# GpSimd takes half of the last three product layers, and gathers move between its products

## The edit

In a tile's last steps GpSimd now gathers pair 5 after product 6, pair 6 after product 7 and pair 7 after the odd product, where all three came after the odd product. In tile 1 it makes one feature's product less in step 6, and VectorE one more. In layer 2 of the tiles below 6, VectorE scales by 13 sums and ScalarE by three. In the last three layers GpSimd scales the whole second half (eight outputs, in two pieces of four), VectorE only the first half; VectorE then sums the eight outputs of the second half, ScalarE the eight of the first. For tile 7 the scaled outputs and the copy of P lie in slots of `prod`, a place of their own for each layer. At the end TensorE sums `z0` before it turns P, two of VectorE's sums of tile 6 stand between `copy_z0_part` and `copy_z0`, and two more after the first scaling of tile 7. ScalarE's sums are reordered, and ten of TensorE's idle-time products (`keep_busy`) stand in place of seventeen.

```diff
 POOL_G_FIRST = [0] * STEPS
 POOL_G = [[0, 0, 1, 1, 1, 1, 2, 2], [0, 0, 1, 1, 1, 1, 2, 2]]
+POOL_G_SECOND = [0, 0, 1, 1, 1, 1, 1, 2]
 POOL_G_LAST = [0, 1, 2, 3, 3, 3, 3, 3]
-GATHERED_AT = [[], [], [0], [1, 2], [3], [4], [], [5, 6, 7]]
+GATHERED_AT = [[], [], [0], [1, 2], [3], [4], [5], [6]]
+GATHERED_LAST = [7]
 N_DVE = STEPS
...
 SHARED = 6
-POOL_O = 5
+POOL_PIECE = F // 4
 SPLIT = 3
-DVE_Z = 14
+DVE_Z = [14, 13]
 def pool_features(t, parity):
     if isinstance(t, int) and t in (0, TILES - 1):
         return POOL_G_LAST if t else POOL_G_FIRST
+    if isinstance(t, int) and t == 1:
+        return POOL_G_SECOND
     return POOL_G[parity]
...
             if is_last(t):
-                return 4 * t + 3 * (layer - 1) + (3 if half else 2 if i >= F // 4 else 1)
+                return 4 * t - 1 + 2 * (layer - 1) + (2 if i >= F // 4 else 1)
             return 4 * t + 2 * (layer - 1) + half + 1
+        def sums_done(t, layer):
+            if is_last(t):
+                return 4 * t + layer - 1
+            return 4 * t + 2 * layer - (1 if pooled(t, layer) else 0)
         def pooled(t, layer):
...
                 return (late_banks[2], late_banks[0], acc[0], acc[1])[c][:, 0:P]
             return mlp_bank(t)[:, c * P:(c + 1) * P]
+        def y_of(t, layer):
+            if is_last(t):
+                flat = prod[:, 16 * (layer - 1):16 * layer, :].rearrange("p s e -> p (s e)")
+                return flat.rearrange("p (h c o e) -> p h c o e", h=2, c=F // 4, o=F // 2)
+            return y[:, :, :, :, :]
         def chunks(t, n, c):
             return n * t + (c + 1 if is_last(t) else n)
+        def p_of(t):
+            if is_last(t):
+                flat = prod[:, SLOT[5]:SLOT[5] + 2, :].rearrange("p s e -> p (s e)")
+                return flat.rearrange("p (c l o i) -> p c l o i", c=F // 4, l=2, o=F)
+            return p_sb[:, :, :, :, :]
         block = ctx.enter_context(nc.Block())
...
                 pool.tensor_tensor(odd[:, :, :], by_pair[:, :, 0, :], by_pair[:, :, 1, :],
                                    ALU.mult).then_inc(odd_mult, 1)
+            def gather_next(t, parity, g):
+                if is_first(t):
+                    pool.wait_ge(turned, g + 1)
+                gather(1 - parity, g)
             def tile(t, parity):
                 for j in range(STEPS):
                     if j == 2 and exists(t + 1):
...
                         pool.wait_ge(idx_loaded[1 - parity], loads(t + 1, 1 - parity))
                     if pool_features(t, parity)[j]:
                         multiply(t, parity, j)
-                    if j == STEPS - 1 and not is_first(t):
-                        multiply_odd(t, parity)
                     if exists(t + 1):
                         for g in GATHERED_AT[j]:
-                            if is_first(t):
-                                pool.wait_ge(turned, g + 1)
-                            gather(1 - parity, g)
+                            gather_next(t, parity, g)
+                if not is_first(t):
+                    multiply_odd(t, parity)
+                if exists(t + 1):
+                    for g in GATHERED_LAST:
+                        gather_next(t, parity, g)
                 if is_first(t):
                     multiply_odd(t, parity)
...
                     pool.wait_ge(z0_ready, t + 1)
                 else:
-                    pool.wait_ge(y_summed, 4 * t + 2)
-                pool.wait_ge(y_shared, 2 * late_count(t) + layer - 1)
-                a = p_sb[:, :, layer - 1, F - POOL_O:F, :].rearrange("p c o i -> p c (o i)")
-                b = h[:, parity, (layer - 1) * F:layer * F]
-                out_ = y[:, 1, :, F // 2 - POOL_O:F // 2, :].rearrange("p c o (i g) -> p c (o i) g", g=F)
-                pool.tensor_tensor(out_, a.unsqueeze(3).to_broadcast([P, F // 4, POOL_O * 4, F]),
-                                   b.unsqueeze(1).unsqueeze(1).to_broadcast([P, F // 4, POOL_O * 4, F]),
-                                   ALU.mult).then_inc(y_pooled, 1)
+                    pool.wait_ge(y_summed, sums_done(t, 1))
+                    pool.wait_ge(y_shared, 2 * late_count(t) + 1)
+                for i in range(0, F // 2, POOL_PIECE):
+                    o = F // 2 + i
+                    a = p_of(t)[:, :, layer - 1, o:o + POOL_PIECE, :].rearrange("p c o i -> p c (o i)")
+                    b = h[:, parity, (layer - 1) * F:layer * F]
+                    out_ = y_of(t, layer)[:, 1, :, i:i + POOL_PIECE, :].rearrange("p c o (i g) -> p c (o i) g", g=F)
+                    pool.tensor_tensor(out_, a.unsqueeze(3).to_broadcast([P, F // 4, POOL_PIECE * 4, F]),
+                                       b.unsqueeze(1).unsqueeze(1).to_broadcast([P, F // 4, POOL_PIECE * 4, F]),
+                                       ALU.mult).then_inc(y_pooled, 1)
             def finish(t, parity):
...
             def copy_p(t):
                 act.wait_ge(p_ready, t + 1)
-                if is_last(t):
-                    act.wait_ge(y_pooled, 1)
-                act.copy(p_sb[:, :, :, :, :], p_ps[:, :, :, :, :]).then_inc(p_copied, 1)
+                act.copy(p_of(t), p_ps[:, :, :, :, :]).then_inc(p_copied, 1)
             def scale_columns(t, parity, layer):
...
                     act.wait_ge(y_summed, 4 * t + 2)
                 a = p_sb[:, :, layer - 1, :, :].rearrange("p c (h o) i -> p h c (o i)", h=2)
                 out_ = y[:, :, :, :, :].rearrange("p h c o (i g) -> p h c (o i) g", g=F)
-                for g in range(DVE_Z, F):
+                for g in range(DVE_Z[layer - 1], F):
                     z = (layer - 1) * F + g
                     last = act.activation(out_[:, :, :, :, g], a, ACT.Copy, scale=h[:, parity, z:z + 1])
                 last.then_inc(y_scaled, 1)
...
                 relu_hid1(t - 2)
                 relu_bank(t, 3)
                 relu_bank(t, 4)
-                sum_layer(t - 1, other, 2, 0)
+                sum_layer(t - 1, other, 2, 0, end=F // 4, whole=False)
                 copy_p(t)
-                sum_layer(t - 1, other, 2, 1, end=F // 2 - SHARED)
+                sum_layer(t - 1, other, 2, 0, first=F // 4)
+                sum_layer(t, parity, 1, 0, end=F // 4, whole=False)
                 relu_hid2(t - 2)
                 copy_h(t - 1)
-                sum_layer(t, parity, 1, 0)
-                sum_layer(t, parity, 1, 1, end=F // 2 - SHARED)
-                copy_score(t - 2)
+                sum_layer(t, parity, 1, 0, first=F // 4)
                 relu_hid1(t - 1)
                 sum_layer(t, parity, 2, 0)
+                copy_score(t - 2)
                 relu_hid2(t - 1)
-                sum_layer(t, parity, 2, 1, end=F // 2 - SHARED)
                 copy_score(t - 1)
                 copy_h(t)
                 relu_hid1(t)
...
                     dve.wait_ge(z0_ready, t + 1)
                     dve.wait_ge(p_copied, t + 1)
-                if layer == 1:
+                if layer == 1 and not is_last(t):
                     need(dve, y_summed, 4 * t - 1 + half if exists(t - 1) else 0)
-                    if half == 1 and is_last(t):
-                        dve.wait_ge(y_shared, 2)
                 if layer == 2 and half == 0:
-                    dve.wait_ge(y_summed, 4 * t + 2)
+                    dve.wait_ge(y_summed, sums_done(t, 1))
                     if is_late(t):
                         dve.wait_ge(y_shared, 2 * late_count(t) + 1)
                 if is_last(t) and half == 0:
                     pieces = [(0, F // 4), (F // 4, F // 4)]
-                elif half == 1 and pooled(t, layer):
-                    pieces = [(0, F // 2 - POOL_O)]
                 else:
                     pieces = [(0, F // 2)]
                 for i, n in pieces:
                     o = half * (F // 2) + i
                     a = p_ps[:, :, layer - 1, o:o + n, :].rearrange("p c o i -> p c (o i)")
-                    z = F if is_late(t) else DVE_Z
+                    z = F if is_late(t) else DVE_Z[layer - 1]
                     b = h[:, parity, (layer - 1) * F:(layer - 1) * F + z]
-                    out_ = y[:, half, :, i:i + n, :].rearrange("p c o (i g) -> p c (o i) g", g=F)
+                    out_ = y_of(t, layer)[:, half, :, i:i + n, :].rearrange("p c o (i g) -> p c (o i) g", g=F)
                     dve.tensor_tensor(out_[:, :, :, 0:z],
                                       a.unsqueeze(3).to_broadcast([P, F // 4, n * 4, z]),
                                       b.unsqueeze(1).unsqueeze(1).to_broadcast([P, F // 4, n * 4, z]),
                                       ALU.mult).then_inc(y_ready, 1)
-            def share_layer(t, parity, layer):
+            def share_layer(t, parity, layer, first=None, end=F // 2):
                 dve.wait_ge(zero_ready, 1)
-                dve.wait_ge(y_ready, scaled(t, layer, 1, F // 2))
-                if pooled(t, layer):
-                    dve.wait_ge(y_pooled, 2 * late_count(t) + layer - 1)
-                for i in range(F // 2 - SHARED, F // 2):
```

(40 more changed lines are left out.)

## The computation

```python
for i in range(3):
    z = einsum('bfe,bge->bfge', x, xk).reshape(B, 256, E)
    z = einsum('bcl,oc->bol', swapaxes(z, 1, 2), Ws[i]) + bs[i][None, :, None]
    z = sum(relu(z), axis=-1); outs.append(z)
    xk = broadcast_to(z[:, :, None], (B, 16, E))
h = concatenate([*outs, dense_ctx], axis=1)
h = maximum(h @ W_top1 + b_top1, 0.0)
h = maximum(h @ W_top2 + b_top2, 0.0)
y = h @ W_top3
```

## Where the time went without the edit

| | before |
|---|---|
| VectorE busy | 281.2 us (91%) |
| GpSimd busy | 246.6 us (80%), and 33.0 us of the idle time before its gathers is "issue" |
| ScalarE busy | 242.2 us (79%) |
| TensorE busy | 243.8 us (79%) |
| ScalarE scaling by one sum, L496 | 24 times, 743 ns each |
| GpSimd scaling five outputs, L393 | 3 times, 2371 ns each |
| granted TensorE clock, 288 to 294 us | 0.72 (1.00 in the windows from 294 us on) |

### One profiled run, no edit

The page is one execution under the profiler, slowest core; times in us unless marked ns, Lnnn a source line. Parts: engine busy times, 40 slices in busy tenths (PEclk is TensorE's granted clock), DMA queues, the critical chain, the costliest instruction groups (busy, mean ns, idle before and its releaser), DMA issues.

```text
span 307.9 us, 5758 instructions
## 1 busy us (share of the span) xinstructions
PE 243.8 (79%) x2141; PEld 114.5 (37%) x2141; DVE 281.2 (91%) x161; ACT 242.2 (79%) x728; POOL 246.6 (80%) x188
## 2 busy tenths in 40 slices
PE   0648897698568698788897798679896897998896
PEld 0423233233223136332552245323542245334774
DVE  0599999979999987999999999999999999999880
ACT  1324444268985969998999989988998988998994
POOL 6777788899888978898889988898889989993330
PEclk9999999799979889999999999999999999999899
DMA  3533321311332032211322032202221030000000
GB/s 98 155 102 107 108 78 37 93 44 29 91 91 69 2 87 73 84 36 43 96 71 70 0 103 74 78 26 63 77 85 53 19 87 0 2 4 1 2 0 1
DMA packets 9310, 18.02 MB, mean 59 GB/s; under 512 B 4554, under 2 KB 5122, under 8 KB 9283
## 3 DMA queue, kind: packets, MB, share of 16 engines
q0 software_dynamic: 6144, 16.79, 19.1%
q1 hardware_dynamic: 3138, 0.87, 1.4%
HBM read 17.64 MB, written 0.00 MB: 57 GB/s over the span
## 4 chain that ended last, share of the span: by engine, by line
PE 26%; ACT 23%; DVE 22%; POOL 13%; issue 12%; DMA 3%; DVEq 0%; ACTq 0%; POOLq 0%
PE acc L844 16%; ACT y L508 14%; POOL rows L328 10%; DVE prod L678 10%; DVE y L726 7%; DVE prod L681 5%; DMA rows<-in_tbl,idx 3%; PE x_ps L818 2%; POOL prod L343 2%; ACT xt L430 2%; ACT relu L449 2%; PE mlp L947 2%; ACT diag L439 1%; PE x_ps L947 1%; ACT hid L522 1%
## 5 line engine op out<-in xcount | busy, mean ns | idle before, releaser
L678 DVE TENSOR_TENSOR prod<-xt,x_ps 128x1024 f32<-128x1024 f32 (+10 forms) x48 | 156.8, 3311 | 3.2 <-ACT xt L430 3.2
L328 POOL DMA_INDIRECT rows<-in_tbl,idx x128 | 122.4, 956 | 35.5 <-issue 33.0
L844 PE MATMUL acc<-prod,w 128*32 128x512 f32 x896 | 112.5, 622 | 30.1 <-ACT relu L449 10.1
L508 ACT ACTIVATE y<-y,bias_all 128x256 f32<-128x256 f32 x232 | 114.6, 502 | 1.3 <-DVE y L726 1.2
L726 DVE TENSOR_TENSOR y<-p_ps,h 128x1792 f32<-128x1792 f32 (+3 forms) x34 | 62.5, 1853 | 4.7 <-ACT y L508 2.6
L818 PE MATMUL x_ps<-ident,rows 128*128 128x128 f32 x256 | 43.0, 301 | 23.0 <-DMA rows<-in_tbl,idx 18.2
L844 PEld LDWEIGHTS acc<-prod,w 128*32 128x32 f32 x896 | 27.4, 112 | 84.4 <-issue 67.3
L430 ACT COPY xt<-x_ps 128x512 f32<-128x512 f32 x64 | 36.9, 588 | 27.4 <-PE x_ps L818 27.2
L681 DVE TENSOR_TENSOR prod<-xt,x_ps 128x3072 f32<-128x3072 f32 (+2 forms) x16 | 53.5, 3376 | 0.0
L818 PEld LDWEIGHTS x_ps<-ident,rows 128*128 128x128 f32 x256 | 30.2, 152 | 49.6 <-issue 36.6
L346 POOL TENSOR_TENSOR prod<-xt 128x1024 f32<-128x1024 f32 (+1 forms) x18 | 48.0, 2699 | 0.1
(11 more groups left out here) (77 smaller groups left out, 159.3 us busy)
## 6 DMA issues: line engine op xcount, KB each, us to landing
rows<-in_tbl,idx POOLq DMA_INDIRECT x128, 2.7
w<-in_W_top SPq DMA_DIRECT2D x1, 512.0 KB
idx<-in_ids SPq DMA_DIRECT2D x8, 8.0 KB, 1.9
w<-in_W_top SPq DMA_DIRECT2D x1, 128.0 KB
h<-in_dense_ctx SPq DMA_DIRECT2D x8, 8.0 KB, 1.9
w_rows<-in_L_rec_Ws SPq DMA_DIRECT2D x1, 48.0 KB
bias_all<-in_L_rec_bs SPq DMA_DIRECT2D x1, 24.0 KB
vec_rows<-in_b_top SPq DMA_DIRECT2D x1, 2.0 KB
```

Of the source, the lines that this page charges most:

```text
L328: pool.indirect_dma_start(out=rows[:, f, :], out_offset=None, in_=tables[f], in_offset=bass.IndirectOffsetOnAxis(ap=idx[:, parity, f:f + 1 ...
L508: last = act.activation(y[:, half, :, i, :], y[:, half, :, i, :], ACT.Relu, bias=bias_all[:, o:o + 1], accum_out=h[:, parity, o:o + 1])
L678: dve.tensor_tensor(out_, a, b, ALU.mult).then_inc(dve_mult, 1)
L844: last = pe.matmul(acc[ACC_OF_BANK[k]][32 * c:32 * c + 32, 0:cols], weights[:, half, :], groups[c][:, :, half * P:(half + 1) * P], start=( ...
```

## Forecast, written ahead of the run

VectorE was to set the pace up to about 275 us, then a chain of z0, two layers and the last tower; 309.8 less 2.0 (tiles) less 2.4 (end) gave 305.4 us, range 303.6 to 307.8 us.

## Measured

The kernel now needs 1.4% less time.

The kernel after takes 305.14 us (median of six runs, 304.48 to 306.16) for 309.81 us before; the ratio is 0.9862, with a 95% interval from 0.9838 to 0.9886. The profiled execution of after took 304.79 us, its trace spans 303.0 us for 307.9 us. VectorE's busy share is 92%, GpSimd's 83%.

A forecast was written before the change was run, and what follows sets the result against it.

The forecast's parts named there:

- the tiles: Gain expected before the end: tile 3's chain earlier, and 13 sums instead of 14 in tiles 2 to 5; 2 us together.
- the end: Gain expected behind the tiles, from z0 coming earlier and a shorter layer 2 of tile 7; 2.4 us.
- z0, which comes earlier in the end: At the end, z0 first and four of VectorE's sums behind its copies: about 2 us earlier, relative to VectorE's last product.
- Layer 1: At the end, from z0's copy: keeps 6.3 us; VectorE's scaling shrinks from 3.22 to some 2.5 us, but it sums more.
- Layer 2: At the end, up to the turning of h: 6.9 us expected for 7.35 us, with ScalarE at eight sums.
- The forecast's way to a slower kernel: Last tower: clock falls with seven fillers less, 4.4 busy us double, ScalarE's scalings delay VectorE; 311 us; slower's chance 0.04.
- The feature less for GpSimd: Tile 1: brings tile 3's chain forward by 1.09 us; VectorE pays about 0.5 us at a place not on it.
- The 13 sums: Layer-2 scaling, tiles 2 to 5: saves VectorE about 0.3 us a tile, 1.2 us in all; ScalarE has room.
- VectorE sets the pace up to 275 us: In the tiles, VectorE was taken to set the pace up to about 275 us, busy nearly without a gap.
- The gathers that moved: End of a tile: they pass only the odd product and nothing waited for them, so no gain was given.
- VectorE's waits of 1.44 and 1.60 us in tile 3: Tile 3: VectorE waits for work TensorE could only begin after GpSimd's product at 90.94 us.

## Review

### Why the prediction was right, and where its terms were not

The forecast was 305.4 us and faster; measured are 305.14 us. That the sum came so near is luck: two terms were off by nearly as much in opposite directions. 2.0 us were expected of the tiles and 2.4 us of the end. With everything in the tiles undone and the new end kept, the kernel took 306.47 us, 3.2 us less than before; the changes in the tiles then bring 1.3 us.

**The main cause of the gain is z0, which comes earlier in the end.** From VectorE's layer-2 scaling of tile 6 to the copy of z0 it took 7.29 us before and takes 4.88 us after, 2.4 us less, of the 4.7 us in all. The forecast named this step (TensorE's turning of P waited for VectorE, and z0's sum stood behind it) and gave it 2 us, counted from VectorE's last product; that was right. Counted so, it is 10.35 us for 12.33 us, 1.98 us less, because VectorE now waits 0.53 us for ScalarE ahead of its layer-2 scaling. With TensorE's order put back to turning P first, and z0's fold behind a tower product of 2.05 us, the stretch from the layer-2 scaling to z0 took 6.43 us and the kernel 306.88 us: the order is 1.55 us of it. The other 0.86 us is VectorE's scaling, of which GpSimd has taken half: it takes 2.29 us for 3.16 us, and in that run TensorE's turning of P started 2.44 us behind the start of the scaling for 3.30 us before. That VectorE sums four outputs ahead of z0's first copy for six did not count there: the copy still waited 0.44 us for TensorE. With z0 first it counts, as the copy (281.30 us) follows the fourth sum without a wait. VectorE's sums stand 0.40 us apart beside GpSimd's scaling (from 279.64 us on, GpSimd busy from 277.53 to 281.36 us), as they did without it (from 277.56 us on before).
**The two layers of tile 7: the right sign for one, and a size that a falling clock took back.** Layer 1 was to keep 6.3 us; it took 6.53 us before and takes 6.76 us, as two sums of tile 6 now stand in it. Layer 2, up to the turning of h, was to shrink from 7.35 to 6.9 us. With the new end alone it took 6.54 us, better than forecast. In the profiled execution of the kernel after it took 7.33 us: a tower product of tile 6 ran in a stretch of granted clock 0.72 and took 3.68 us for 2.05 us, and the turning of h stood behind it and five fillers. The forecast's way to a slower kernel was a falling clock in the last tower; here it came one tower earlier, and cost 0.8 us. It is no rarity: of the six profiled kernels with the new end, four show tile 6's tower product at 3.46 to 3.78 us for 2.05 us. A fifth, the one with 14 sums put back, shows it in the last tower, as the forecast feared: the product took 3.39 us, and the time from the turning of h to the end of the span was 7.91 us for 6.60 us. That is 1.3 us, where the forecast had more than 4. Whether the seven fillers less bring these falls isn't shown; the kernel before, with all seventeen, shows one at the same time.

**The feature less for GpSimd: right in size.** Less work for GpSimd in tile 1 was to bring tile 3 forward by 1.09 us. With that feature put back, the kernel took 306.01 us, and VectorE's scaling behind its last product came 1.27 us later.

**The 13 sums: expected 1.2 us, and they gave some 0.3 us where GpSimd sets the pace.** Scaling by 13 sums instead of 14 was to save VectorE 0.3 us in each of four tiles. The step that failed is that VectorE sets the pace up to 275 us. It did so in the profiled execution of the kernel before only because the waits of tile 3 had made it late: it took 33.85 us a tile, GpSimd 34.0 us, so VectorE was catching up by 0.15 us a tile. With 13 sums VectorE needs 33.58 us a tile and, once it is not late, waits for TensorE and ScalarE, which wait for GpSimd: 0.23 to 0.26 us before each scaling. VectorE's scaling behind its last product starts 1.82 us after GpSimd's last product of tile 7 does in the kernel after, 1.83 us with the gathers put back and 1.86 us with the feature put back. With 14 sums it was 3.6 us, in an execution in which the clock had made VectorE late. The saving is real where VectorE is late: after the same fall of the clock in tile 3 it needed 156.70 us to the end of the tiles with 14 sums and 155.36 us with 13. The gathers that moved got nothing in the forecast, and brought nothing that shows: with them put back behind the odd product the kernel took 304.80 us.

**What the forecast did not see: part of tile 3's wait was the clock.** It put VectorE's waits of 1.44 and 1.60 us in tile 3 down to GpSimd's late product. After, the scaling behind them came 2.87 us earlier, and that product was 1.25 us of it. The other 1.6 us came because TensorE, after 2.33 us of idle time, ran at half its clock. With five fillers in that idle time of the kernel before, and nothing else, the clock stayed at 1.00, VectorE's scaling came 1.54 us earlier and the kernel took 308.62 us for 309.77 us. In the profiled execution of the kernel after the clock did not fall there, though TensorE waited as long; with the same tiles and another end it did. So this part of the trace's difference is the execution's and not the change's.

**Where the tiles' gain went.** VectorE's scaling behind its last product starts 3.16 us earlier after than before, but the tiles are worth 1.3 us in the time. Against the run with the new end alone, that scaling starts 3.29 us earlier and the end takes 1.39 us longer: 0.79 us is the tower product at half clock, and 0.44 us is VectorE's wait for ScalarE, whose sums of tile 6 started only 1.75 us earlier (272.38 for 274.13 us). These sums start 2.24 and 2.26 us after GpSimd's last product in the two runs, and that product came 1.73 us earlier (270.14 for 271.87 us): what counts is GpSimd's gain, not VectorE's.

Open is how much of the measured difference each of the small parts makes: the runs of one kernel differ by up to 2.4 us, so feature, gathers and sums are told apart by the traces and not by the times. No run has the old split of the last layers in the new order, so what GpSimd's half is worth by itself is read from the 0.86 us above and from layer 2, and isn't measured in the time. It was not tried to keep the clock up in the end of after.

### What to carry to other kernels

At the end of a kernel, put what releases the longest chain first in every engine's queue, and work that only fills a wait behind it: this order alone brought z0 1.55 us earlier here. An engine at 80% busy can set the pace when the gaps in it are its own issue time; compare the length of a tile on each engine before you relieve the busiest one. When one execution shows a wait behind a product of odd length, look at the granted clock of that stretch before you charge the wait to the engine that came last.

### What the runs showed of the hardware

After an idle stretch of 2.3 us in tile 2 TensorE's granted clock fell to 0.50 for some 3 us in four of the seven profiled kernels that have this wait (before, for one, from 106 to 109 us), and stayed at 1.00 in three. The Trainium skill, page "TensorE: Matmul & The Clock Gate", section "What's actually happening", says that the gate has two levels, 1.2 and 2.4 GHz, and follows how busy the engine was; the levels agree with the trace. That page of the Trainium skill says that the moment of a change differs from run to run. Here not only the moment differs: of two kernels with the same tiles, the profile of one shows the fall behind this wait, and that of the other shows none.

With fillers in that one wait, ten runs of the kernel lay between 308.56 and 308.76 us, where thirteen runs of the kernel before lay between 308.58 and 311.01 us. The four fastest of these thirteen, 308.58 to 308.75 us, lie where the ten lie, with a mean granted clock of 0.983 to 1.00; the other nine took 309.71 us or more, with 0.961 to 0.983. So much of what looked like the noise of the measurement went with this one idle stretch and the clock behind it.
